# Attention and expert stage in one block, with the front of four expert chunks in the last 13 attention steps

### Which function is being tuned?

```python
h = tok_embedding(x)                                  # (8, 1024, 128)
# attention, on layernorm(h)
q, k = _ln(silu(xn) @ w_q + b_q), _ln(silu(xn) @ w_k + b_k)
w = softmax(einsum("bhid,bhjd->bhij", qh, kh), axis=-1)
o = einsum("bhij,bhjd->bhid", w, vh)
h = h + silu(o) @ w_o + b_o
# experts, on y = layernorm(h)
probs, idx = top_k(softmax(y @ router_w.T), 2)        # first 128 tokens of an expert are kept
hid = gelu(y @ w1.T + b1)
h = h + (hid @ w2.T + b2) * sum_of_kept_probs
```

### What was edited?

`attend` and `finish` become one function with one block, so that the engines no longer meet between them. Four things are different.

1. The front of chunks 0 to 3 moves into the last 13 steps of the last pair. PE gets `front(step)` after the values of a step: `project` of chunks 0, 1, 2 and 3 in steps 53, 54, 58 and 60, `transpose_y` of 0 and 1 in steps 57 and 59, `route` of 0 and 1 in steps 60 and 62. ACT gets `tanh` of 0 to 3, `copy_y_t` and `exponential` of 0 and 1 in steps 52 to 63. DVE does its part after its last maximum. `norm` of these four chunks runs on DVE instead of ACT. Slots then run from 0 to 8.
2. The sums are loaded, inverted and stored once per pair of batches, in turns 2 and 4 of the next pair on SP and after step 24 on DVE; the last pair's at the end.
3. SP loads outputs, inverted sums and embedding rows of the first four chunks in turn 5 of the last pair, and outputs of chunks 4 and 5 in turn 7.
4. PSUM banks and some buffers of the expert stage are those of attention (`psU` is `psS`, `hid` is `prob`), and several rings have 2 buffers where they had 4, with waits for the reuse.

```diff
-        attend(nc, qk_parts, v_rows, o_cols, inv_l, h_rows, stacks, maxima, stores, inputs)
+        attend_and_finish(nc, c, qk_parts, v_rows, o_cols, inv_l, h_rows, stacks, maxima, stores, inputs, out)
         until_finish.close()
-        finish(nc, c, h_rows, o_cols, inv_l, inputs, out)
...
-        sums = sb("early_sums", [early_rows * HALVES, BANK])
+        sums = sb("out_sums", [P, PIECE])
...
+        half_o = ring("half_o", 2, [P, CHUNK])
+        y = ring("y", 2, [P, TILES, DIM])
+        logit = ring("c_logit", 2, [P, TILES, EXPERTS])
+        hid = prob
+        psU = [psS[0], psS[1]]
+        psD = [psS[2], psO]
+        psP = psM[0][:, 0, :]
+        psT = psM[0][:, 1, :]
+        psR = [psM[1][:, i, :].rearrange("p (j n) -> p j n", j=2) for i in range(2)]
...
+        SLOTS_V = range(CHUNKS // 2 + 1)
...
+                def load_sums(p):
+
+                    for i in range(2):
+                        sp.wait_ge(o_stored[i], 16 + 16 * GROUPS * 2 * p)
+                    if p > 1:
+                        sp.wait_ge(inv_stored, 16 * (p - 1))
+                    rows = by_head(o_cols)[(p - 1) * SUM_ROWS:p * SUM_ROWS, HD, :]
+                    sp.dma_start(sums[:, :], in_pieces(rows, PIECE)).then_inc(sums_loaded, 16)
+
+                def store_inverse(p):
+                    sp.wait_ge(sums_inverted, p)
+                    sp.dma_start(in_pieces(inv_l[(p - 1) * SUM_ROWS:p * SUM_ROWS, :], PIECE), sums[:, :]).then_inc(inv_stored, 16)
...
                         load_next(p, e, last)
-                        if last:
-                            sums_of_early(e)
-                        if last and e == SETS - 2:
+                        if p and e == 2:
+                            load_sums(p)
+                        if p and e == 4:
+                            store_inverse(p)
+                        if last and e == 5:
+                            sp.wait_ge(inv_stored, 16 * p)
                             for w in range(WAYS):
+                                load_outputs(sp, 0, w, o_cols, inv_l, inputs)
                                 load_h(sp, 0, w, h_rows, inputs)
                         if last and e == SETS - 1:
-                            sp.wait_ge(inv_stored, 16)
-                            for w in range(WAYS):
-                                load_outputs(sp, 0, w, o_cols, inv_l, inputs)
+                            for u in (4, 5):
+                                sp.wait_ge(o_done, u - WAYS + 1)
+                                load_outputs(sp, u // WAYS, u % WAYS, o_cols, inv_l, inputs)
                         store(p, e)
...
+                load_sums(PAIRS)
+                for u in (4, 5):
+                    sp.wait_ge(h2_done, u - WAYS + 1)
+                    load_h(sp, u // WAYS, u % WAYS, h_rows, inputs)
...
+                store_inverse(PAIRS)
+                sp.wait_ge(inv_stored, 16 * PAIRS)
+                for v in SLOTS_V:
...
+                def front(step):
+                    if step == 53:
+                        project(0)
+                    if step == 54:
+                        project(1)
+                    if step == 57:
+                        transpose_y(0)
+                    if step == 58:
+                        project(2)
+                    if step == 59:
+                        transpose_y(1)
+                    if step == 60:
+                        project(3)
+                        route(0)
+                    if step == 62:
+                        route(1)
...
                         elif p:
                             add_values(p - 1, PAIR - 1)
+                        if last:
+                            front(step)
...
+                def front(step):
+                    if step == 52:
+                        tanh(0)
+                        tanh(1)
+                    if step == 55:
+                        tanh(2)
+                        tanh(3)
+                    if step == 58:
+                        copy_y_t(0)
+                    if step == 60:
+                        copy_y_t(1)
+                    if step == 62:
+                        exponential(0)
+                    if step == 63:
+                        exponential(1)
...
+                def invert_sums(p):
+                    dve.wait_ge(sums_loaded, 16 * p)
+                    nc.vector.reciprocal(sums[:, :], sums[:, :]).then_inc(sums_inverted, 1)
...
-                        if last and step == PAIR - LEAD:
-                            dve.wait_ge(sums_loaded, 16)
-                            nc.vector.reciprocal(sums[:, :], sums[:, :]).then_inc(sums_inverted, 1)
+                        if p and step == 3 * TOKT:
+                            invert_sums(p)
...
+                divide(0)
+                divide(1)
+                silu(0)
+                divide(2)
+                silu(1)
+                divide(3)
+                for u in (0, 1):
+                    residual(u)
+                    statistics(u)
+                    aggregate(u)
+                silu(2)
+                silu(3)
+                norm(0)
+                norm(1)
+                residual(2)
+                statistics(2)
+                aggregate(2)
+                shift(0)
+                residual(3)
+                statistics(3)
+                aggregate(3)
+                shift(1)
+                divide(4)
+                divide(5)
+                find_top(0)
+                find_top(1)
+                choose(0)
+                choose(1)
+                norm(2)
+                norm(3)
                 for v in SLOTS_V:
...
+                    if v == 0:
+                        invert_sums(PAIRS)
```

More of the change, by code:

```diff
@@ L898, in attend, with ring, late, by_tile @@
         inv_stored = sem("inv_stored")
+        def ring(name, n, shape, dt=F32):
+            return [sb(f"{name}{i}", shape, dt) for i in range(n)]
+        def late(name):
+            return ctx.enter_context(nc.semaphore("c_" + name))
+        def by_tile(v):
+            return v.rearrange("p (t n) -> p t n", t=TILES)
+        o_in, inv_in, h_in = inputs["o_in"], inputs["inv_in"], inputs["h_in"]
+        half_o = ring("half_o", 2, [P, CHUNK])
+        so = ring("so", WAYS, [P, CHUNK])
+        h2 = ring("h2_", HELD, [P, TILES, DIM])
@@ L900, in attend, with real, projection @@
+        down_done = late("down_done")
+        res_done = late("res_done")
+        res_stored = [late(f"res_stored{w}") for w in range(WAYS)]
+        def real(u):
+            return 0 <= u < CHUNKS
+        def projection(u):
+            return psD[1] if u % 2 and u >= WAYS else psP
+        SLOTS_V = range(CHUNKS // 2 + 1)
         with nc.Block() as block:
@@ L1438, in down, with pair @@
                         last.then_inc(down_done, 1)
+                def front(step):
[14 more added lines that the diff above has]
+                        route(1)
+                def pair(p, last):
+                    for step in range(PAIR):
+                        ahead = step + LEAD
+                        units = find_max(p, ahead) if not (last and ahead >= PAIR) else iter(())
+                        for hh in range(GH):
+                            score(p, step, (hh,))
+                            next(units, None)
+                        if step:
+                            add_values(p, step - 1)
+                        elif p:
+                            add_values(p - 1, PAIR - 1)
+                        if last:
+                            front(step)
+                    if last:
+                        add_values(p, PAIR - 1)
+                pe.wait_ge(out_cleared, 1)
+                for step in range(LEAD):
+                    for _ in find_max(0, step):
+                        pass
+                for p in range(PAIRS):
+                    pair(p, p == PAIRS - 1)
                 for v in SLOTS_V:
@@ new lines, in pair @@
+                def pair(p, last):
+                    for step in range(PAIR):
+                        ahead = step + LEAD
+                        if not (last and ahead >= PAIR):
+                            find_max(p, ahead)
+                        if ahead % TOKT == 0 and not (last and ahead > PAIR):
+                            turn_maxima(p, ahead // TOKT - 1)
+                        if p and step == 3 * TOKT:
+                            invert_sums(p)
+                for step in range(LEAD):
+                    find_max(0, step)
+                    if step == TOKT:
+                        turn_maxima(0, 0)
```

432 lines of the change are left out of this document (218 added, 214 removed).

### Where does the old version spend its time?

How to read it: one execution, slowest core, us unless ns; L and a number is a source line. 1 busy time by engine, 2 the same in 40 slices (tenths; PEclk the granted TensorE clock), 3 DMA queues, 4 the chain that set the end, 5 groups by cost and what they waited for, 6 DMA issues and landing times. The chain is left out here.

```text
span 1140.0 us, 29425 instructions
## 1 busy us (share of the span) xinstructions
PE 1002.7 (88%) x12048; PEld 528.8 (46%) x12048; DVE 918.5 (81%) x1792; ACT 789.2 (69%) x1518; POOL 205.3 (18%) x317
## 2 busy tenths in 40 slices
PE   0586677559999999999999999999999985899998
PEld 0474566403444434444434334344434423677876
DVE  3667876888889999998989889889898823789974
ACT  1557768404787887887878778787788794576763
POOL 7668755430000000000000000000000000111100
PEclk9987777856999999999999999999999997899999
DMA  3123956460252242342342342342320024243011
GB/s 77 62 85 103 206 111 189 150 139 3 42 94 39 52 84 39 57 79 40 61 75 40 58 78 39 58 78 40 60 55 12 14 95 136 67 135 99 28 38 38
DMA packets 81341, 84.15 MB, mean 74 GB/s; under 512 B 23985, under 2 KB 58358, under 8 KB 81206
## 3 DMA queue, kind: packets, MB, share of 16 engines
q1 hardware_dynamic: 79158, 78.07, 31.0%
q0 software_dynamic: 2048, 4.20, 1.5%
HBM read 47.73 MB, written 34.08 MB: 72 GB/s over the span
## 5 line engine op out<-in xcount | busy, mean ns | idle before, releaser
L1139 DVE TENSOR_REDUCE b_neg_max<-psM 128x1 f32<-128x1024 f32 x512 | 603.3, 1220 | 71.2 <-PE psM L1037 67.9
L1111 ACT ACTIVATE prob<-psS 128x512 f32<-128x512 f32 x1024 | 529.0, 603 | 160.5 <-PE psS L1057 160.5
L1037 PE MATMUL psM<-ks,qs 96*32 96x512 bf16 x4096 | 414.6, 393 | 18.6 <-PEq L900 14.8
L1057 PE MATMUL psS<-qs,ks 99*32 99x512 bf16 x4096 | 403.7, 382 | 10.1 <-ACT prob L1111 4.5
L1071 PE MATMUL psO<-prob,vs 128*17 128x512 f32 x2048 | 266.2, 592 | 0.2 <-ACT prob L1111 0.2
L1057 PEld LDWEIGHTS psS<-qs,ks 99*32 99x32 bf16 x4096 | 113.3, 96 | 213.9 <-ACT prob L1111 100.7
L1037 PEld LDWEIGHTS psM<-ks,qs 96*32 96x32 bf16 x4096 | 112.7, 97 | 177.4 <-DVE b_neg_max L1139 80.4
L932 POOL CAST mpart<-b_neg_max 128x16 bf16<-128x16 f32 x32 | 6.3, 196 | 639.0 <-DVE b_neg_max L1139 625.9
L1071 PEld LDWEIGHTS psO<-prob,vs 128*17 128x17 f32 x2048 | 59.2, 98 | 52.3 <-ACT prob L1111 1.1
L1350 ACT ACTIVATE hid<-c_psU,b_sb 128x512 f32<-128x512 f32 x64 | 43.9, 688 | 46.1 <-PE c_psU L1423 46.1
L322 POOL DMA_INDIRECT emb<-in_table,idx x64 | 65.5, 1023 | 19.8 <-issue 14.6
(11 more groups left out here) (133 smaller groups left out, 949.9 us busy)
## 6 DMA issues: line engine op xcount, KB each, us to landing
qk_parts<-qk_part SPq DMA_DIRECT2D x48, 256.0 KB, 2.7
qs<-qk_parts SPq DMA_DIRECT2D x192, 64.0 KB, 3.6
ks<-qk_parts SPq DMA_DIRECT2D x96, 128.0 KB, 4.2
o_cols<-ot SPq DMA_DIRECT2D x32, 256.0 KB, 4.3
qs<-mpart_t SPq DMA_DIRECT2D x384, 1.0 KB, 1.7
v_rows<-vrow SPq DMA_DIRECT2D x16, 272.0 KB, 2.3
vs<-v_rows SPq DMA_DIRECT2D x8, 544.0 KB, 6.2
h_rows<-h SPq DMA_DIRECT2D x16, 256.0 KB, 5.1
```

The lines of the kernel that those rows point to most:

```text
L1037: last = nc.tensor.matmul(psM[count % MRING][q * HP:(q + 1) * HP, n, :], qs[buf][0:DATA_ROWS, half, hh, at + q * HP:at + (q + 1) * HP], ks ...
L1057: last = nc.tensor.matmul(psS[unit % SRING][q * HP:(q + 1) * HP, :], ks[buf][0:ROWS, GH * gb + hh, tile * P + q * HP:tile * P + (q + 1) * HP],
L1111: nc.scalar.activation(prob[step % PRING][:, hh, :], psS[unit % SRING][:, :], ACT.Exp).then_inc(score_free, 1)
L1139: nc.vector.tensor_reduce(neg_max[e % 2][:, unit:unit + 1], psM[count % MRING][:, :, :], AX.XY, ALU.max, negate=True).then_inc(max_free, 1)
```

### How long did it take before?

| | |
|---|---|
| median of 3 runs | 1142.87 us (1141.01 to 1144.1) |
| the profiled execution, its own time | 1141.88 us |
| its span, first to last instruction | 1140.0 us |
| TensorE busy | 1002.7 us, 88% |
| VectorE busy | 918.5 us, 81% |
| ScalarE busy | 789.2 us, 69% |
| mean granted TensorE clock | 0.936 of full speed |

### What did the forecast say?

PE bounds the expert stage, a PE-ACT ring the last attention steps, nobody the hole between. -33.9 + 9.2 + 7.6 = -17.1 us gives 1125.8 on the median, stated as 1125, range 1117 to 1133.

### Faster or slower?

Change in run time: -1.0%.

The changed kernel took 1131.07 us (median of 4 runs, 1129.93 to 1132.31), the kernel before on the same chip 1143.48 us (1141.01 to 1144.63). The ratio is 0.9895, with a 95% interval of 0.9882 to 0.9907: 12.4 us less. The forecast was 1125, its range 1117 to 1133. The sign and the mechanism came as forecast. The time lies 6 us above the number, and one term, the sums, was too small. The profiled execution of the changed kernel took 1132.31 us, its span 1130.5, against 1140.0 before: -9.5, where -17.1 was forecast.

What follows compares the result with a forecast made beforehand.

Steps and rivals of the forecast that it cites:

- the sums: Sums loaded per pair in attention: DVE waits for them and PE stands still; costs 7.6 us, 5.0 to 9.0.
- The hole closes: Hand-over from attention to expert stage: 56.8 us from last exponentials to slot 1 become 22.9; gain 33.9, 31 to 35.
- E: End of attention's last exponentials, at 945.29 us before the change; forecast to come 13 to 20 us later.
- The table load: ACT at the hand-over, before the first gelu: 1.28 us; by the skill's 2.66 us the gain would be 32.5.
- The front: Last 13 attention steps: inserts cost 7.1 us on PE and 2.1 on ACT, together 9.2, 8 to 12.
- the stops: Attention, DVE late for the sums and PE standing: 4.4 us in pair 1, 2.7 in pair 2, 0.5 in pair 3.
- rival B: Hand-over: PE's gaps lower its clock, first half of slot 0 at half speed; 8 to 9 us, 1133; chance 0.14.
- The landing: Time for the sums' load to arrive: 3.5 us taken, between 2.2 on an idle queue and 4.2 among other loads.
- the signs: Expected after the change: exponentials end later, DVE waits 3.5 and 2 us, steps 53 to 62 lengthen, clock stays up.
- The rest, counted as nothing: Turn 5's loads, placements of the last set, later loads and stores, smaller rings: counted as 0 us.
- A: Attention: sums land as DVE comes by, or score banks hide it; only reciprocals remain, 1 us; 1118; chance 0.14.
- C: Step 53: PE waits at project(0) for turn 5's loads and the clock falls; 27 us, 1152; chance 0.10.

Runs made afterwards that it cites:

- the two versions without a wait: The changed kernel with DVE's reciprocal of the sums six steps later, 1121.89 us, or with the load of the sums ahead of the nine loads, 1120.39 us.

### Why was the prediction right, and where it was wrong?

**The hole closes: right.** Forecast -33.9, measured -33.5. Of its steps, the transposes came at E + 4.7 instead of 4.5. DVE began this `norm` at E + 3.4 (3.6 forecast), a `norm` takes 1.07 us (2.14 for two) and not the 0.87 of its nearest row, within the bound of twice that, and PE began 0.2 us behind its end. The rest of the slot took 18.5 instead of 18.0 + 0.4. The table load was weighed rightly: `gelu` came 0.01 us behind the 1.28 us row, and the 2.66 us of the Trainium skill ("ScalarE: Activation LUTs", What ACT_TABLE_LOAD costs) show nowhere.

**The front: right, from two errors that partly cancel.** Forecast +9.2, measured +10.0. The `tanh` pairs cost 0.73 and 0.72 us, not 1.06 each: a pair takes 1.17 us, and ACT's instructions overlap by 0.13 us at either end of it, which the sum of durations leaves out. By ACT's starts, a step with one `project` is 1.33 to 1.35 us longer (1.11 forecast), one with a `transpose_y` 0.70 (0.47), the one with the last `route` 1.16 (0.84). That is 0.2 to 0.3 us for each insert, the size of the estimate that stood as a bound and should have been in the sum. That the change of shape is its cause, as the estimate had it, no run shows. No insert waited for its input, and PE did not wait at `project(0)`; only DVE waited 1.14 us for chunk 3's inverted sums at `divide(3)`, and nothing waited for DVE there.

**The sums: right in mechanism, too small in size.** Forecast +7.6, bounds 5.0 to 9.0; measured +13.5 in the profiled execution, 9 to 11 between medians against the two versions without a wait, and 12.5 alone in the kernel before. The 13.5 are 4.1 + 3.7 of PE's stops, 1.8 + 2.1 on top of them and 1.8 from set 21 on. The forecast had 4.4 + 2.7 for the stops, 0.5 for pair 3 and nothing on top. So the stops were forecast to within 0.7 us in all, and most of the miss is the clock.

- The clock. I priced PE's stop at its length. Behind it PE ran some 3 us at the lower level, and the two stops cost 3.9 us more than their lengths. The stop of the hand-over was asked about as rival B, with the fall after 945 as its ground; the same question at the sums' stop, forecast at over 4 us, was not put.
- The landing. I took 3.5 us; in pair 1 the reciprocal starts 510.50 - 506.63 = 3.9 us after the issue, in pair 2 687.56 - 683.04 = 4.5. The rule of the Trainium skill that spoke against the edit ("DMA: Bandwidth & Descriptors", Queues, rings and completion order: a semaphore rises only behind every earlier write of the same DMA engine) agrees: with the loads ahead the sums land at the loaded time of 4.2 us or thereabouts, and sent ahead of them they hold nobody up. This doesn't separate that rule from mere queueing for bandwidth. By the end that it pointed to, 9.0, the forecast would have been 1126.4.
- The stops. In pair 2 the landing of 4.5 instead of 3.5 makes the wait 1.0 longer. The sums went out 0.4 us later than worked out from the rows of before (683.04 is 15.6 us behind the mark of set 19, 676.24 would have been 15.2), and DVE got there 0.2 us sooner. That would make 4.3; PE stood for 3.7. In pair 1 the landing makes the 4.4 into 4.8, and PE stood for 4.1. So PE stood some 0.6 us less than DVE's delay less the 0.3 that was taken off; where that went is not shown.

In pair 3 the reciprocal waited for nothing, as forecast (0.5). From set 21 to the last set the changed kernel still lost 1.8 us. The two versions without a wait lost 0.5 and 0.7 there, so about 1 us of the profiled execution stays unexplained.

**The range: right in part by luck.** The sums went past their own bound of 9.0 in the profiled execution. The bounds of the terms, added straight, are -22 to -10, so 1121 to 1133 from the median of before, and not the 1119 to 1130 that the prediction gives; the 1131 lies inside because the other two terms came near their middle, and the stated range reached to 1133 for rival B, which did not come. Of the signs, the end of the exponentials was forecast 13 to 20 us later and came 24.1 later: the sums and the front together were too small. DVE's waits were forecast at 3.5 and 2 us and were 4.22 and 3.86. The other signs came.

**The rest, counted as nothing: right with its cover.** Without the front, PE waits 2.93 us for the placements of the last set behind turn 5's loads. The prediction named that cover, but gave no price for its loss.

**The rivals.** A (no stall for the sums, 1118) is not what the change does; the two versions without the wait show what it would have been, 1120 to 1122. B did not come at the hand-over, where the clock stayed at 1.00; its mechanism came at the sums' stops, first some 450 us sooner. C is refuted: chunk 0's loads were there when PE reached `project(0)`.

### What carries over to other kernels?

A small load that an in-order engine waits for belongs ahead of a burst of loads in the same queue, or its consumer some steps later. Either was worth 9 to 11 us here, and neither takes an instruction more. A stop of TensorE where it is the bound can cost more than its length: of the stops in attention here, all of 2.9 us and longer had a stretch at the lower clock behind them. So ask about the clock at every new stop, not only at the one that the change is about. Where two engines form a ring, a step with an insert on each cost only the longer of the two here (a `tanh` pair beside `project`), so put them into the same step.

### What did the runs show of the hardware?

I had not expected that a stop of about 4 us inside dense matmul work brings the clock down after the work has begun again: 1.00 in the 3 us in which PE stands, 0.88 in the next 2, 0.51 in the 3 behind them, then 1.00. A stop behind a wait of 6.8 us brought it down before PE was back and for longer (0.65 from 509 to 512, then 0.50 and 0.54 to 517). Of the two stops behind waits of 1.3 to 1.6 us one brought it down and one did not, and the gap of 1.28 us at the hand-over did not. What decides in those is open.
